# A mixture-of-experts block on one core: finer row limits, four fixed experts instead of twelve, residual rows in the first accumulator, and later scatters in the attention stage

### What does this kernel compute?

```python
x = x + attn(layernorm(x))                  # 16 heads of 16, window 32, 16 global tokens; inner residual as well
h = layernorm(x)
scores = softmax(h @ gate_w.T)              # 64 experts
topk_w, topk_idx = top_k(scores, 6); topk_w = topk_w / topk_w.sum(-1)
buf[e, pos] = h[token]                      # at most C = 384 rows of each expert
eo = (silu(buf @ w_gate.T) * (buf @ w_up.T)) @ w_down.T      # F = 176
y[token] += eo[e, pos] * topk_w
x = x + y + (silu(h @ sh_gate.T) * (h @ sh_up.T)) @ sh_down.T   # FS = 352
```

### What was edited?

In the attention stage the scatters of a block now wait for the scores of the next block. Steps 0 to 3 alone have a fixed expert (0 to 3), and the other 60 take the rest in order of count, with limits in steps of 4 in h (8 in rows); the row loads are no longer rounded up to a multiple of 16 partitions. The counting and sorting stand earlier between the pairs of the shared expert, and weights of steps 4 to 11 are loaded once the order is known. `acc_a` is filled with `X1` (residual and shared expert of the first 12 blocks) instead of zeros. At the end the sum is `XA + XB`, and the shared expert of the last four blocks is added on top of it from PSUM. The graded branch is now the `If`, and the end of the program stands inside each branch.

```diff
-LEVELS = ((4, 128), (4, 120), (8, 112), (12, 104), (12, 96), (8, 88), (4, 80))
-HALF = [P] * AHEAD + [h for n, h in LEVELS for _ in range(n)]
+FIXED = UN
+LEVELS = ((1, 128), (2, 124), (2, 120), (1, 116), (1, 112), (9, 108), (8, 104), (8, 100), (8, 96), (6, 92), (2, 88),
+          (8, 84), (3, 80), (1, 72))
+HALF = [P] * FIXED + [h for n, h in LEVELS for _ in range(n)]
...
             def expert_rows(e, j, first, nt, half=P):
-                h = (half + 15) // 16 * 16
-                sp.dma_start(XG[0:h, j, 0:nt, :],
-                             slots[bass.ds(e, 1), first:first + nt * h, :].rearrange("e (p t) r -> p (e t) r", t=nt))\
+                sp.dma_start(XG[0:half, j, 0:nt, :],
+                             slots[bass.ds(e, 1), first:first + nt * half, :].rearrange("e (p t) r -> p (e t) r", t=nt))\
...
+            sp.wait_ge(order_ready, 1)
+            for j in range(UN, UN + 2):
+                weights(expert(j), j)
             sp.wait_ge(routed, 1)
             for j in range(UN):
                 expert_rows(j, j, 0, 2)
-
-            sp.wait_ge(order_ready, 1)
+            weights(expert(UN + 2), UN + 2)
...
+            for j in (0, 2):
+                sp.wait_ge(y_stored[j], 16 * 2 * EX // UN)
+            for q in range(4):
+                sp.dma_start(held(XA, q), quarter(acc_a, q)).then_inc(a_in[q], 16)
+            for j in (1, 3):
+                sp.wait_ge(y_stored[j], 16 * 2 * EX // UN)
             for q in range(4):
                 sp.dma_start(held(XB, q), quarter(acc_b, q)).then_inc(b_in[q], 16)
...
+            pe.wait_ge(macc_ready, NT)
...
             for p in range(3, NPAIR):
+                pair_gate(p)
                 if p == 3:
...
-                if p == 4:
                     pe.wait_ge(rank_ready, 1)
                     pe.wait_ge(x2t_evac, NT)
...
-            with pe.If(full > 0):
+            with pe.If(full < 1):
+                experts(2, EX, graded_half)
+                closing_pairs()
+            with pe.Else():
                 experts(2, EX, even_half)
                 experts(1, 2 * EX, even_half)
...
-                    for acc, done in ((acc_a, a_ready), (acc_b, b_ready)):
-                        act.dma_start(acc.rearrange("(p n) d -> p (n d)", p=P).rearrange("p (n w) -> p n w", w=na),
...
+            def residual_out(q):
+
+                act.wait_ge(x1_ready, NT)
+                if q < NT // NQ - 1:
+                    act.wait_ge(sh_add, (q + 1) * NQ)
+                act.dma_start(quarter(acc_a, q), held(X1, q)).then_inc(a_ready, 16)
...
+            def total(q):
+                xa, xb = (v[:, q * NQ:(q + 1) * NQ, :] for v in (XA, XB))
                 dve.wait_ge(a_in[q], 16)
...
                 dve.wait_ge(b_in[q], 16)
...
+                dve.tensor_tensor(xa, xa, xb, ALU.add).then_inc(sum_ready[q], 1)
+
+            def tail_add(p):
+                dve.wait_ge(d2_done, p + 1)
+                dve.wait_ge(sum_ready[3], 1)
+                for t in range(2):
+                    b = NL + 2 * p + t
+                    dve.scalar_tensor_tensor(out=XA[:, b, :], in0=PS[:, pair_home(p)[1], t * D:(t + 1) * D],
+                                             scalar=res_shift[:, b:b + 1], in1=XA[:, b, :],
+                                             op0=ALU.add, op1=ALU.add).then_inc(tail_added, 1)
...
+            def closing():
+                dve.wait_ge(d2_done, NPAIR)
+                tail_product(NPAIR)
+                total(0)
+                total(1)
+                tail_product(NPAIR + 1)
+                total(2)
+                total(3)
+                tail_add(NPAIR)
+                tail_add(NPAIR + 1)
...
-                    if live(b1):
-
-                        pool.wait_ge(s_done, 2 * (b1 + 1))
+                    if live(s):
+
+                        pool.wait_ge(s_done, 2 * (s + 1))
...
-            pool.wait_ge(a_ready, 16)
+            pool.wait_ge(a_ready, 16 * 4)
             pool.wait_ge(b_ready, 16)
```

More of the change, by code:

```diff
@@ L313, in build @@
         y_stored = sem2("y_stored", UN)
-        b_closed = sem("b_closed")
         a_in, b_in = sem2("a_in", 4), sem2("b_in", 4)
-        a2_added = sem("a2_added")
-        a_added, out_stored = sem("a_added"), sem("out_stored")
+        tail_added, out_stored = sem("tail_added"), sem("out_stored")
         sum_ready = sem2("sum_ready", 4)
@@ L494, in step @@
                         weights(j, j)
[L495 to L502, removed]
-            steps(step)
[L507 to L511, removed]
+            steps(step)
+            sp.wait_ge(order_ready, 1)
+            for j in range(UN, UN + 2):
+                weights(expert(j), j)
             sp.wait_ge(routed, 1)
@@ L515, in _ @@
                 expert_rows(j, j, 0, 2)
-            sp.wait_ge(order_ready, 1)
-            full = sp.value_load(crowded[0:1, 0:1], min_val=0, max_val=T)
-            with sp.If(full > 0):
+            weights(expert(UN + 2), UN + 2)
+            for t in range(TPE):
+                sp.wait_ge(tile_zeroed[t], 16 * ZN)
+            sp.wait_ge(b_ready, 16)
+            weights(expert(UN + 3), UN + 3)
+            sp.wait_ge(pt_done, RG * NT)
+            for j in range(UN + 4, UN + 7):
+                weights(expert(j), j)
+            sp.wait_ge(pv_done, RG * NT)
+            weights(expert(AHEAD - 1), AHEAD - 1)
+            full = sp.value_load(crowded[0:1, 0:1], min_val=0, max_val=T)
+            with sp.If(full < 1):
+                for p in range(EX - UN):
+                    sp.wait_ge(et_done, p + 1)
+                    sp.wait_ge(idx_ready, p + 1)
+                    n = p + UN
+                    expert_rows(expert(n), n % UN, 0, 2, HALF[n])
+                    if p + AHEAD < EX:
+                        sp.wait_ge(dn_done, p + 1)
+                        weights(expert(p + AHEAD), p % AHEAD)
+            with sp.Else():
                 with sp.Fori(0, EX // AHEAD - 1) as i:
@@ L547, in _ @@
                     rest(p, EX + p)
[L548 to L557, removed]
+                for j in range(UN):
+                    sp.wait_ge(y_stored[j], 16 * 3 * EX // UN)
             def tokens(v, q):
@@ L561, in tokens @@
                 return v[q * n:(q + 1) * n, :].rearrange("(t p) d -> p t d", p=P)
-            sp.wait_ge(b_closed, 1)
+            for j in (0, 2):
[4 more added lines that the diff above has]
+                sp.wait_ge(y_stored[j], 16 * 2 * EX // UN)
             for q in range(4):
                 sp.dma_start(held(XB, q), quarter(acc_b, q)).then_inc(b_in[q], 16)
-            for q in range(4):
+            for q in range(3):
                 sp.wait_ge(sum_ready[q], 1)
-                sp.dma_start(tokens(out, q), held(X1, q)).then_inc(out_stored, 16)
-            sp.wait_ge(out_stored, 16 * 4)
+                sp.dma_start(tokens(out, q), held(XA, q)).then_inc(out_stored, 16)
+            for p in range(NTP):
+                sp.wait_ge(tail_added, 2 * p + 2)
+                b = NT - NTL + 2 * p
+                sp.dma_start(out[b * P:(b + 2) * P, :].rearrange("(t p) d -> p t d", p=P), XA[:, b:b + 2, :])\
+                  .then_inc(out_stored, 16)
+            sp.wait_ge(out_stored, 16 * (3 + NTP))
         @block.tensor
@@ L916, in _ @@
             pair_down(1)
+            pe.wait_ge(macc_ready, NT)
+            pe.wait_ge(gexp_ready, NT)
+            pe.wait_ge(topi_ready, NT)
+            pe.matmul(cnt_ps, ones[:, :], Macc[:, :], start=True, stop=True).then_inc(cnt_done, 1)
             for p in range(3, NPAIR):
+                pair_gate(p)
                 if p == 3:
[L920 to L923, removed]
-                if p == 4:
                     pe.wait_ge(rank_ready, 1)
@@ L928, in _ @@
                     pe.matmul(sorted_ps, count_e[:, :], at_rank[:, :], start=True, stop=True).then_inc(order_done, 1)
-                pair_gate(p)
                 pair_up(p, pair_halves())
@@ L1004, in experts, with closing_pairs @@
                 in_flight(pe, step, half is even_half)
-            with pe.If(full > 0):
+            def closing_pairs():
+                pair_gate(NPAIR)
+                pair_up(NPAIR, pair_halves())
+                pair_gate(NPAIR + 1)
+                pair_down(NPAIR)
+                pair_up(NPAIR + 1, pair_halves())
+                pair_down(NPAIR + 1)
+            with pe.If(full < 1):
+                experts(2, EX, graded_half)
+                closing_pairs()
+            with pe.Else():
                 experts(2, EX, even_half)
                 experts(1, 2 * EX, even_half)
[L1009 to L1018, removed]
+                closing_pairs()
         @block.scalar
@@ L1090, in step @@
                     act.wait_ge(zero_ready, 1)
-                    for acc, done in ((acc_a, a_ready), (acc_b, b_ready)):
-                        act.dma_start(acc.rearrange("(p n) d -> p (n d)", p=P).rearrange("p (n w) -> p n w", w=na),
```

(85 more changed lines are left out.)

### Where does the old version spend its time?

The page is one execution under the profiler, slowest core; times in us unless marked ns, Lnnn a source line. Parts: engine busy times, 40 slices in busy tenths (PEclk is TensorE's granted clock), DMA queues, the critical chain, the costliest instruction groups (busy, mean ns, idle before and its releaser), DMA issues. The chain is left out here.

```text
span 552.7 us, 13512 instructions
## 1 busy us (share of the span) xinstructions
PE 521.4 (94%) x4267; PEld 434.0 (79%) x4267; DVE 357.4 (65%) x1111; ACT 302.1 (55%) x899; POOL 348.6 (63%) x356
## 2 busy tenths in 40 slices
PE   8799999999999898989999999999999999999953
PEld 7698999989899796877777777877887878777642
DVE  4967989899999986645555555555455555465325
ACT  3788878999999732023444444444444545445300
POOL 4473353775665688603666667677777776688845
PEclk9799998999999899999999999999999999999986
DMA  8999999952552272224999999999999999965477
GB/s 290 404 380 388 401 391 394 329 211 87 175 194 93 83 263 102 95 85 102 232 223 226 223 234 225 231 238 243 238 230 234 239 250 233 214 104 84 46 219 254
DMA packets 68851, 122.80 MB, mean 222 GB/s; under 512 B 12769, under 2 KB 45345, under 8 KB 65697
## 3 DMA queue, kind: packets, MB, share of 16 engines
q0 software_dynamic: 25664, 54.83, 38.6%
q1 hardware_dynamic: 40960, 62.00, 36.2%
q10 hardware_dynamic: 2144, 5.00, 2.5%
HBM read 59.48 MB, written 60.42 MB: 217 GB/s over the span
## 5 line engine op out<-in xcount | busy, mean ns | idle before, releaser
L1849 POOL DMA_INDIRECT acc_a<-YE,dest x64 | 97.8, 1527 | 65.7 <-ACT YE L1232 42.9
L1835 POOL DMA_INDIRECT expert_rows<-XR,slot x96 | 95.5, 995 | 51.8 <-issue 27.8
L1849 POOL DMA_INDIRECT acc_b<-YE,dest x64 | 97.5, 1524 | 36.0 <-ACT YE L1232 17.6
L1232 ACT ACTIVATE YE<-PS,wsel 128x256 f32<-128x256 f32 (+6 forms) x128 | 53.6, 470 | 97.1 <-PE PS L980 95.2
L1058 ACT ACTIVATE SMX<-SMX,smax 128x112 f32<-128x112 f32 x256 | 75.2, 390 | 3.1 <-DVE smax L1458 3.0
L1643 DVE TENSOR_TENSOR HE<-SL,PS 128x256 f32<-128x256 f32 (+6 forms) x64 | 24.2, 378 | 72.6 <-ACT SL L1219 72.3
L1634 DVE COPY XET<-PS 128x512 f32<-128x512 f32 (+6 forms) x64 | 38.5, 603 | 23.5 <-PE PS L946 23.5
L959 PE MATMUL PS<-XET,W 128*128 128x256 f32 (+4 forms) x192 | 41.2, 358 | 0.0
L959 PEld LDWEIGHTS PS<-XET,W 128*128 128x128 f32 x192 | 32.3, 189 | 9.0 <-issue 7.7
L1219 ACT ACTIVATE SL<-PS 128x256 f32<-128x256 f32 (+6 forms) x64 | 22.4, 350 | 30.2 <-PE PS L959 29.2
L1444 DVE SCALAR_TENSOR_TENSOR SMX<-PS,mask 128x448 f32<-128x448 f32 x64 | 35.4, 617 | 3.9 <-PE PS L630 3.8
(11 more groups left out here) (237 smaller groups left out, 1147.2 us busy)
## 6 DMA issues: line engine op xcount, KB each, us to landing
expert_rows<-zero POOLq DMA_DIRECT2D x24, 1088.0 KB, 14.0
W<-in_w SPq DMA_DIRECT2D x24, 368.0 KB, 3.7
XB<-in_w SPq DMA_DIRECT2D x15, 368.0 KB, 3.3
SMX<-in_w SPq DMA_DIRECT2D x15, 368.0 KB, 3.6
XG<-expert_rows SPq DMA_DIRECT2D x20, 272.0 KB, 4.3
XG<-expert_rows SPq DMA_DIRECT2D x20, 238.0 KB, 3.8
XG<-expert_rows SPq DMA_DIRECT2D x20, 204.0 KB, 3.6
W<-in_w SPq DMA_DIRECT2D x24, 128.0 KB, 3.6
```

The lines of the kernel that those rows point to most:

```text
L1232: act.mul(YE[0:h, e.slot, t, :], PS[0:h, 5 + t, e.odd * D:(e.odd + 1) * D], wsel[0:h, e.slot, t:t + 1]).then_inc(y_ready, 1)
L1835: pool.indirect_dma_start(rows, bass.IndirectOffsetOnAxis(ap=slot[:, d2 % UN, k:k + 1], axis=0), XR[:, d2 % UN, :], None, bounds_check=EX ...
L1849: pool.indirect_dma_start(target, bass.IndirectOffsetOnAxis(ap=dest[0:h, e.slot, t:t + 1], axis=0), YE[0:h, e.slot, t, :], None, bounds_ch ...
```

### How fast was the old version?

| | us |
|---|---|
| median of 3 runs | 556.55 (555.84 to 556.78) |
| profiled execution, its own time | 554.51 |
| its span in the profile | 552.7 |
| TensorE busy (share of the span) | 521.4 (94%) |
| VectorE busy | 357.4 (65%) |
| ScalarE busy | 302.1 (55%) |
| GpSimd busy | 348.6 (63%) |
| DMA, mean over the span | 222 GB/s |

### What did the forecast say?

TensorE, busy without a gap in the expert stage, was taken as the bound. The terms -9.5 - 1.5 - 1.0 + 0.5 gave -11.5 us, or 545.0 us, with a range of 541.0 to 552.0.

### Did it help?

The edit cost 2.8% of the run time.

The changed kernel takes 571.52 us (median of 10 runs) against 555.72 us of the kernel before (10 runs beside it): the ratio is 1.028, 95% interval 1.0243 to 1.0318. It is slower by 2.8%, about 15.8 us. Three of the ten runs were in a slower state; without them the median is 570.46 us, and the kernel is slower all the same. The profiled execution has a span of 571.3 us, against 552.7 us.

The account below looks back on a forecast made before the run.

Parts of the forecast that it names:

- The matmuls' rows: Expert stage, TensorE: 408 fewer rows over the 64 row limits, at 23.4 ns each, save 9.5 us.
- The scatters: Expert stage, GpSimd: two scatters need 3.46 us an expert, the smallest experts come near that; 0.5 us taken back.
- The rival: Expert stage, DMA: limits not rounded to 16 spread unevenly over full engines, 47 experts wait 0.4 us, 564 us; slower 0.09.
- The later scatter wait in the attention stage: Attention stage: moving the scatters behind the next scores shifts work off the path and gives nothing.
- The start of the expert stage: Before the expert stage: fall-through branch and earlier order of experts start it 1 to 2 us sooner, counted as -1.5 us.
- The end: End of program: fewer additions, but the last pair's down projection becomes the path; only 1 us or so won back.

### Why was the prediction wrong?

The main cause of the measured outcome: the new row limits are no multiples of 16 at 47 of the 64 experts, and transfers of such a number of rows are slower to issue and to land. (Before, this was so at 24 experts only, and their row loads were rounded up.) The expert stage had almost no slack against that, because each scatter-add waits for the landing of the one two experts earlier. With the same limits in the matmuls but row loads and scatters rounded up to a multiple of 16, the kernel took 542.85 us, against 571.52 us; so the uneven transfers cost 5.2%, about 29 us, and the rest of the change is a gain of 2.4%. That the chain of landings is the way in which they cost it was shown by scattering into four accumulators in turn, each scatter waiting for the one four experts back: with every uneven transfer left in, the kernel took 547.44 us. (That kernel leaves out the reading back of the two added arrays at the end.)

The medians add up so: +29 us for the uneven transfers, and about -13 us for all the rest (0.9757 of 555.4 us), which holds some +2 us of the scatter wait; together the 15.8 us measured.

- **The matmuls' rows, -9.5 us: right.** The forecast priced 408 fewer rows at 23.4 ns each. Where nothing held it, TensorE's time for one expert was 4.72 us at 128 rows and 3.95 us at 96, which is 24 ns for a row. With the transfers rounded, the stage from the first to the last copy of transposed rows took 255.8 us instead of 266.2, 10.4 us less.
- **The scatters, +0.5 us: the step that failed.** The forecast compared TensorE's step with GpSimd's issue time alone, 2 x (1.43 + 0.30) = 3.46 us, and took both numbers from a row of an expert with 80 rows, a multiple of 16. Two things were missing. First the landing: the chain per two experts is one issue, the second scatter's flight and the reaction. Before, at 104 rows, it took on average 7.65 us from the first issue to the second landing and 0.86 us more to the next issue, together 8.5 us for two experts or 4.26 us for one, and TensorE's step there was 4.14 us. The chain was as long as the step, and GpSimd fell behind there without TensorE waiting yet; a TensorE busy for 20.00 of 20.00 us said that it was the limit, not that it was the only one. Second the size: at 92 rows a scatter took 1.93 us to issue, at 116 and 124 rows 2.1 and 2.2 us, and these 18 scatters alone, rounded up, gave back 2.4% (13 us; the row loads were rounded up with them and without). In all, the stage was 23.3 us longer than with row loads and scatters rounded (279.1 against 255.8) where the forecast had allowed 0.5 us.
- **The rival, uneven transfers over the DMA engines, 564 us: its cause is what happened,** and slower had been given a chance of only 0.09. Its way was another in part: crowded engines alone do not explain the loss, as four accumulators gave back 4.6% with the same uneven transfers; the late landings cost through the chain. The removed line, which rounded the row loads up to 16, was in the diff. Its price of 0.4 us for each of 47 experts, 19 us, was smaller than the 29 us measured. In the changed kernel the semaphore of a row load, the counter that tells of its landing, rose once 0.4 to 0.7 us after the issue and then 4 more times at 92, 116 and 124 rows, 10 times at 100 and 12 times at 108; at multiples of 16, and at every load of the kernel before, it rose 16 times and not before 1.8 us (a few of these records are missing). The Trainium skill, page "DMA: Bandwidth & Descriptors", section "Why a DMA increments its semaphore by 16 and not by 1", says that a transfer runs on as many engines as the largest number up to 16 that divides the slowest dimension on both of its sides. By that rule 92, 116 and 124 rows run on 4 engines, 100 on 10 and 108 on 12. The trace agrees for the row loads, with the 4, 10 and 12 late rises above. For the scatters no run shows how many engines they used, only that the slowest to issue are just those of 92, 116 and 124 rows. The loads of 92 rows landed in 5.8 to 7.8 us, and rounded up to 96 in 3.1 to 5.2 us. The row loads alone, rounded back, gave 1.6% (8.7 us).
- **The later scatter wait in the attention stage, put at nothing: a small loss.** Put into the kernel before alone, it cost 0.38% (0.1 to 0.66%), 2.1 us; taken out of the changed kernel, it gave about 0.9%. It shifts work, but a block of that stage then takes 11.02 us instead of 10.84.
- **The start of the expert stage, -1.5 us: right.** From the last value matmul of the attention stage to the first copy of transposed rows it was 43.9 us instead of 46.4, 2.5 us less; five other profiles with this change have 43.3 to 44.0 us. TensorE's idle gap at the branch, 2.2 us before, is gone.
- **The end, -1.0 us: right.** From the last scatter to the end it was 22.2 us instead of 23.8 (22.2 to 24.2 in four other profiles with this end), with the down projection of the last pair on the path as forecast.

### What carries over to other kernels?

Before a stage is made shorter on the engine that limits it, work out each loop of waits around it, with the flight time of the transfer in it and not only the issue: two experts' worth of issue, landing and reaction was 8.5 us here at 104 rows, before the change, against 8.3 us of TensorE for two steps. Grade the work of TensorE as finely as you like, but keep the partition count of the transfers at a multiple of 16; moving up to 12 empty rows more was worth 29 us. A price per transfer should be read from a row of the same kind of size, since 80 and 92 rows do not cost in proportion to each other.

### What did the runs show of the hardware?

- The issue of a 1 KB-a-row scatter-add on GpSimd did not follow the number of rows: 1.43 us at 80 and 96 rows, 1.48 at 112, 1.55 at 128, but 1.47 at 84, 1.58 to 1.61 at 88, 100, 104, 108 and 120, 1.92 at 92, 2.1 at 116 and 2.2 at 124.
- The semaphore of a row load rose a different number of times by the row count: 16 times, 1.8 us or more after the issue, at multiples of 16; otherwise once at 0.4 to 0.7 us and then 4 times at 92, 116 and 124 rows, 10 at 100, 11 at 88, 12 at 72 and 108, 13 at 104, 14 at 84 and 15 at 120.
- The uneven sizes add packets of 8 bytes: 2,530 from the sixth expert on before, 8,382 after, 1,215 with row loads and scatters rounded and 2,975 with the row loads and the scatters of the nine experts rounded. Rounding the row loads alone left them at 8,382, so 18 scatters made some 5,400 of them.
- A short disturbance near the start of a loop without slack is carried on: with the scatters of the nine slow experts uneven, 108 rows took 4.52 us a step, with them rounded 4.24 us, though the scatter of 108 rows itself stayed at 1.58 us (row loads rounded in both). It landed in 5.9 us in the first case and in 5.6 us in the second; why the flight itself is longer there is open.
